# Selection lanes in a PSUM bank, and the root bias moved into the rectification: a two-stage graph network on one core

## The edit

The ring gets three banks in place of four, and the freed bank holds a copy of the lane numbers, which the compare of the selection matrices reads. The place of a tile in the ring becomes its number modulo 24, worked out by multiply and shift, once per direction. The root bias is kept as a column per layer, both halves of the lanes, and is added in the instruction that rectifies the turned rows; the addition to the untransposed rows, and the wait on it before they are stored, go.

```diff
-BANKS = 4
-PARAMETER_LOADS = 21
+BANKS = 3
+PARAMETER_LOADS = 24
...
-                ch.link(nc.vector.tensor_scalar(ring_i[:, :], ring_i[:, :], 8 * BANKS - 1, 6, ALU.bitwise_and, ALU.logical_shift_left))
+                ch.link(nc.vector.tensor_scalar(fours_i[:, :], ring_i[:, :], -(-65536 // (8 * BANKS)), None, ALU.mult))
+                ch.link(nc.vector.tensor_scalar(fours_i[:, :], fours_i[:, :], 16, None, ALU.logical_shift_right))
+                ch.link(nc.vector.tensor_scalar(fours_i[:, :], fours_i[:, :], -8 * BANKS, None, ALU.mult))
+                ch.link(nc.vector.tensor_tensor(ring_i[:, :], ring_i[:, :], fours_i[:, :], ALU.add))
+                ch.link(nc.vector.tensor_scalar(ring_i[:, :], ring_i[:, :], D, None, ALU.mult))
...
+        self.lanes = s.ps("lanes", [P, 512])
+        self.lanes_there = s.sem("lanes_there")
...
         self.nc.vector.memset(self.zeros[:, :], 0.0).then_inc(self.zeroed, 1)
+        self.nc.vector.tensor_copy(self.lanes[:, 0:P], self.k.lanes[:, :]).then_inc(self.lanes_there, 1)
+        dve.wait_ge(self.lanes_there, 1)
...
-        self.nc.vector.tensor_tensor(self.oh[:, at % 3], self.k.lanes[:, :].unsqueeze(1).to_broadcast([P, 8, P]),
+        self.nc.vector.tensor_tensor(self.oh[:, at % 3], self.lanes[:, 0:P].unsqueeze(1).to_broadcast([P, 8, P]),
...
-                    dve.wait_ge(root_read, 4 * g + 4)
-                    nc.vector.tensor_tensor(zt, zt, k.root_b[:, layer, :].unsqueeze(1).to_broadcast([P, J, D]), ALU.add).then_inc(z_made, 1)
...
-                    nc.vector.tensor_scalar(rows_t[:, g % 3, :], ps_t[:, g % 2 * 512:g % 2 * 512 + 512], 0.0, None, ALU.max).then_inc(kept, 1)
+                    nc.vector.tensor_scalar(rows_t[:, g % 3, :], ps_t[:, g % 2 * 512:g % 2 * 512 + 512], k.root_b[:, layer:layer + 1], 0.0, ALU.add, ALU.max).then_inc(kept, 1)
...
-                    sp.wait_ge(z_made, g + 1)
...
-                    load(k.root_b[:, l, :], a["L1_gnn_root_b"][l:l + 1, :].to_broadcast([P, D]))
+                    for twice in range(2):
+                        load(k.root_b[twice * D:(twice + 1) * D, l:l + 1], col(a["L1_gnn_root_b"][l, :]))
```

More of the change, by code:

```diff
@@ L867, in layer_steps @@
         root_read = s.sem("root_read")
-        z_made = s.sem("z_made")
         summed = s.sem("summed")
@@ L1573, in __init__ @@
         self.final_b = s.sb("final_b", [P, D])
-        self.root_b = s.sb("root_b", [P, LAYERS, D])
+        self.root_b = s.sb("root_b", [P, LAYERS])
         self.eps = s.sb("eps", [P, 1])
```

## The computation

```python
# x: 50000 x 64 nodes; src, dst: 25000 edges (dst sorted); all float32
h = max(layernorm(x), 0)
x = x + L0(h)        # segment mean of (h[src] + edge_attr) by dst, added to (1+eps)*h,
                     # two linear + batchnorm + relu steps
h = max(layernorm(x), 0)
x = x + L1(h)
def L1(x):           # N_LAYERS = 3
    xs = [x]; h = x
    for l in range(3):
        out1 = seg_mean((h @ lin1_w[l].T)[src], dst, n)
        out2 = seg_mean((h @ lin2_w[l].T)[dst], src, n)
        h = relu(h @ root_w[l].T + root_b[l] + out1 + out2)
        xs.append(h)
    return concat(xs, -1) @ final_w.T + final_b
```

## Where the time went without the edit

| what | value |
|---|---|
| time, median of 3 runs | 3878.38 us (3875.73 to 3881.05) |
| profiled execution: its own time / its span | 3883.04 us / 3881.2 us |
| mean granted TensorE clock | 0.733 of full speed |
| busy: TensorE, VectorE, GpSimd, ScalarE | 3065.8, 2447.8, 2123.2, 1175.5 us |
| L723 compare in the layers (VectorE) | 450 x 1226 ns |
| L958 root bias addition (VectorE) | 150 x 692 ns |
| L755 eviction of a tile in the layers (ScalarE) | 2400 x 330 ns |
| L758 clearing of a bank in the layers (ScalarE) | 300 x 590 ns |

### One profiled run, no edit

How to read it: one execution, slowest core, us unless ns; L and a number is a source line. 1 busy time by engine, 2 the same in 40 slices (tenths; PEclk the granted TensorE clock), 3 DMA queues, 4 the chain that set the end, 5 groups by cost and what they waited for, 6 DMA issues and landing times. The chain is left out here.

```text
span 3881.2 us, 57099 instructions
## 1 busy us (share of the span) xinstructions
PE 3065.8 (79%) x14649; PEld 2287.0 (59%) x14649; DVE 2447.8 (63%) x5072; ACT 1175.5 (30%) x3754; POOL 2123.2 (55%) x1771
## 2 busy tenths in 40 slices
PE   6660332788879989978578998978998997899888
PEld 1110000455554443266468888868888886888887
DVE  9980996555543336678635855862783784487376
ACT  0000220122222214366423443323343332334333
POOL 1000774888800000077568787728777764877874
PEclk9875555665655559978757977985995897698598
DMA  0001443222215435599614944851792683287275
GB/s 18 19 19 26 139 142 120 36 47 47 44 40 160 145 99 129 125 272 319 222 46 146 310 143 136 263 208 22 236 302 60 208 270 130 73 288 246 57 211 169
DMA packets 317980, 552.52 MB, mean 142 GB/s; under 512 B 89101, under 2 KB 89419, under 8 KB 317627
## 3 DMA queue, kind: packets, MB, share of 16 engines
q1 hardware_dynamic: 228155, 471.47, 36.5%
q0 software_dynamic: 78400, 52.30, 7.9%
q10 hardware_dynamic: 11200, 25.91, 2.4%
HBM read 267.89 MB, written 281.55 MB: 142 GB/s over the span
## 5 line engine op out<-in xcount | busy, mean ns | idle before, releaser
L770 POOL DMA_INDIRECT layer_msg<-m_tab,kept_other x1176 | 1386.3, 1179 | 535.6 <-issue 319.7
L745 PE MATMUL layer_ps_ring<-layer_msg,layer_oh 128*128 x7140 | 1122.3, 329 | 188.4 <-POOLq L56 126.3
L745 PEld LDWEIGHTS layer_ps_ring<-layer_msg,layer_oh 128*128 128x128 f32 x7140 | 1099.3, 244 | 244.6 <-issue 239.5
L723 DVE TENSOR_TENSOR layer_oh<-kept_lanes,kept_match 128x1024 f32<-128x1024 f32 x450 | 550.9, 1226 | 670.4 <-PE layer_ps_ring L745 669.4
L755 ACT ACTIVATE layer_mean<-layer_ps_ring,kept_inv 128x64 f32<-128x64 f32 x2400 | 525.1, 330 | 1249.6 <-PE layer_ps_ring L745 1248.1
L337 POOL DMA_INDIRECT sorted<-early_pay,early_spot x196 | 203.9, 1041 | 642.2 <-POOLq L93 582.7
L337 POOL DMA_INDIRECT sorted<-attr_attr,early_spot x196 | 193.7, 988 | 429.0 <-POOLq L93 369.5
L770 POOL DMA_INDIRECT msg_own<-h_tab,early_other x196 | 327.8, 1673 | 103.6 <-issue 57.9
L745 PE MATMUL edges_ps_ring<-msg_own,edges_oh 128*128 x1190 | 237.2, 386 | 80.3 <-DVE edges_oh L723 35.4
L745 PEld LDWEIGHTS edges_ps_ring<-msg_own,edges_oh 128*128 128x128 f32 x1190 | 226.9, 294 | 99.2 <-issue 99.1
L755 ACT ACTIVATE edges_mean<-edges_ps_ring,kept_inv 128x64 f32<-128x64 f32 x400 | 87.5, 330 | 429.4 <-PE edges_ps_ring L745 429.4
(11 more groups left out here) (247 smaller groups left out, 4243.1 us busy)
## 6 DMA issues: line engine op xcount, KB each, us to landing
layer_y<-y_tab SPq DMA_DIRECT2D x200, 256.0 KB, 4.6
m_tab<-layer_m SPq DMA_DIRECT2D x100, 512.0 KB, 4.4
layer_turned_in<-t_tab SPq DMA_DIRECT2D x150, 256.0 KB, 4.4
y_tab<-layer_y SPq DMA_DIRECT2D x150, 256.0 KB
z_tab<-layer_mean SPq DMA_DIRECT2D x150, 256.0 KB, 3.7
layer_z<-z_tab SPq DMA_DIRECT2D x150, 256.0 KB, 3.2
m_tab<-fin_m SPq DMA_DIRECT2D x50, 512.0 KB
t_tab<-layer_rows_t SPq DMA_DIRECT2D x100, 256.0 KB, 3.2
```

Of the source, the lines that this page charges most:

```text
L723: self.nc.vector.tensor_tensor(self.oh[:, at % 3], self.k.lanes[:, :].unsqueeze(1).to_broadcast([P, 8, P]), self.k.match[:, d, 8 * n:8 * n ...
L745: add = self.nc.tensor.matmul(self.ring[:, bass.ds(place, D)], self.oh[:, hot % 3, q, :], msg[:, bass.ds(chunk, D)], start=False, stop=Tru ...
L770: self.nc.gpsimd.indirect_dma_start(out=to(q), out_offset=None, in_=table, in_offset=bass.IndirectOffsetOnAxis(ap=index(q), axis=0), **({" ...
```

## Measured

The edit saved 2.1% of the run time.

The changed kernel takes 3795.11 us (median of 4 runs, 3791.18 to 3797.14) beside 3877.06 us before: ratio 0.9786, 95% interval 0.9772 to 0.9799. That is 82 us less, inside the predicted range, 57 us above the predicted time. The profiled execution has a span of 3793.0 us (3881.2 before).

The account below looks back on a forecast made before the run. GpSimd's gathers were taken to pace each layer's first pass and TensorE most of the second. Gains of 38 us a layer, 114 us in three, plus 26 us in the first aggregation made 140 us: 3738 us, range 3665 to 3825 us.

Parts of the forecast that it names:

- two gathers of the trace before: GpSimd gathers of 1.86 and 0.95 us: a compare with two SBUF operands holds a gather up, one reading PSUM does not.
- First pass over the chunks: Each layer's first pass, paced by GpSimd: 196 gathers fall from about 290 to about 247 us; 30 us a layer gained.
- TensorE takes over: First pass after the change: 75 steps and 50 root groups need some 240 us of TensorE, more at low clock.
- The bias addition's 104 us of VectorE: 150 deleted additions over two SBUF operands in the layers; VectorE's own 104 us of them lies off the path.
- Start of the second pass: Beginning of each layer's second pass, before TensorE paces it: 8 us a layer gained.
- The rest of the second pass: Most of each layer's second pass, taken as paced by TensorE; given no term in the sum.
- The first aggregation: Stage whose gathers with addition average 1673 ns and wait behind 75 more compares: 26 us gained.
- The way to the other side: With three banks TensorE may wait for ScalarE: 0.5 us at 350 banks, 175 us, ending at 3913 us; slower 0.07.

## Afterwards

### Why the prediction was right in its mechanism and too high in its gain

The main cause is shown. Putting the lane numbers into PSUM takes the compare's second SBUF operand away, and gathers that start during a compare are no longer held up: the mean gather fell from 1179 to 952 ns, and with the compare alone turned back to SBUF it was 1177 ns and the kernel took 3889.4 us, no gain left (ratio to before 1.001). The prediction read this from two gathers of the trace before, one of 1.86 us that starts in a compare with two SBUF operands and one of 0.95 us under operations with an operand in PSUM, and that reading held: before, 431 of the 1176 layer gathers began inside a compare and took 1.80 us in the median; after, 378 did, and none took more than 0.954 us. What lifts the mean after above 0.94 us is the second pass's addition of sums, which still has two operands in SBUF: 52 gathers began inside one, and the longest took 1.44 us.

The second cause of the outcome lies in the same change: with the bias addition put back and the lanes left in PSUM the kernel took 3775.1 us (ratio 0.9707), 20 us less than as changed, so the moved bias lost time.

The Trainium skill's page "SBUF — State Buffer", section "Who interferes with whom", says that a VectorE instruction with at most one SBUF input, outside the modes that use both of its ports, leaves GpSimd alone, and the 0.94 us of the gathers inside a compare after agree. The same section says that a VectorE instruction with two SBUF inputs contends with GpSimd instructions that read SBUF, but takes it, as inferred, that a `tensor_tensor` does not hold up GpSimd's descriptor generation; the 1.86 us before and the loss of the gain with SBUF lanes differ from the latter for these gathers, and the measurement decides.

The terms of the sum, against the two traces:

- First pass over the chunks (three layers, two passes each), 30 us a layer expected, 19 us measured (58.2 us over three layers). The part in which TensorE has only ring products (those that sum the gathered rows) gave 15 us and then ran into TensorE: 24 steps in one piece of 82.18 us at 3.42 us a step, where GpSimd's 2.6 gathers of 1.25 us a step would need 3.3 us. The prediction had said that TensorE takes over, "more where the clock is low"; it did not price that clock. Its 2.01 us a step was a row at the high clock, and 24 steps at 3.42 us are 34 us a layer more: a pass that it put at some 290 us before and 260 us after took 311 to 314 us and 292 to 294 us. The part with root products could give little: its 49 steps need 186 us by the prediction's own 2.01 us for eight pairs and 1.78 us for a root group, and it had taken 191 to 195 us before.
- The bias addition's 104 us of VectorE were called off the path, so taking it away was priced at nothing. That step failed. Without it the part of the first pass with root products takes 14 us more over the three layers (565.3 against 551.3 us), and an addition of zeros in its place brings the 14 us back (551.3 us); the bias tile at its old width, with the other tiles at their old addresses, does not (563.2 us). The move thus gave back about a seventh of what the compare brought. Some 10 of the 14 us are idle time of TensorE ahead of ring products (21 us as changed, 11 us with the zeros). Whether it is VectorE's later turn or the later store of the sums that helps TensorE is open: the addition of zeros restored both together.
- Start of the second pass, 8 us a layer expected, 13 us measured (40.2 us in all). GpSimd's lead at the end of the first pass is larger (by the last root product it has begun 233 or 234 of a layer's 392 gathers, 207 to 210 before), and it stays ahead: with no gathers at all in the second pass the kernel took 3795.7 us and this stretch kept its 90 us.
- The rest of the second pass was taken as unchanged: 6 us more over three layers, no more than it varies from kernel to kernel (678 to 687 us).
- The first aggregation, 26 us expected, gave 2.5 us. The prediction gives no working for it; 196 gathers times the 0.12 us by which the mean (1673 ns) lay above an undisturbed gather with addition (1.55 us) are 24 us, and that is GpSimd's time and not the stage's. The stage, from its first VectorE instruction to the first of the next, went from 486.1 to 483.6 us, and with lanes in PSUM in this stage alone the kernel took 3886.9 us (ratio 0.9995). The gathers did not set the end of the stage: the last of them starts 20 us sooner (1044.7 for 1064.7 us), and the last bank is cleared at the same time (1157.5 for 1157.1 us), as these rows show, first before, then after.

```profile
L770 POOL DMA_INDIRECT msg_own<-h_tab,early_other x196: 1538/1547/2582, 678.9 to 1064.7; - x196
...
L758 ACT COPY edges_ps_ring<-edges_zeros x50: 589/589/591, 707.6 to 1157.1; 128x512 f32<-128x512 f32 x50
```

```profile
L778 POOL DMA_INDIRECT msg_own<-h_tab,early_other x196: 1538/1547/1675, 682.5 to 1044.7; - x196
...
L766 ACT COPY edges_ps_ring<-edges_zeros x50: 589/589/590, 710.5 to 1157.5; 128x512 f32<-128x512 f32 x50
```

- Not in the sum: 3.6 us ahead of the first aggregation (that stage began at 678.4 us before and at 682.0 us after). With the three added parameter loads undone and the longer list arithmetic kept it began at 680.3 us, so each seems to have about half. Another 3.1 us lie between that stage and the layers, and were not traced further.

Of the 52 us between the forecast 140 us and the 88 us by which the spans differ, 31.8 us are the first pass, 23.5 us the first aggregation, 6.0 us the rest of the second pass and 6.7 us the stretches that were not in the sum; the start of the second pass gave 16.2 us more than its term.

The way to the other side, TensorE waiting for one of three banks (175 us), did not come: its waits that a cleared bank ended are 18.7 us before and 19.8 us after. Some bank waits may be booked under "issue" (41.5 and 52.0 us). With three banks, the moved bias and the lanes from SBUF the kernel took 3889.4 us, ratio 1.001 (0.9994 to 1.0027), so bank and bias together cost at most some 10 us where the gathers are slow. No run gave the fourth bank back with the lanes in PSUM; so the bank's price is bounded and not isolated.

### What to carry to other kernels

When GpSimd issues gathers, look in the timeline for those that take longer than the shortest, and for the VectorE instruction that ran when they began; one operand in PSUM freed them here at no cost to that instruction (1224 ns, 1226 before). Price the saving by the stage that waits for the gathers and by what the next engine needs at the clock that the rows grant it, not by the gathers' mean. An instruction that costs nothing on its own engine may still hold the others in step: take each half of a double change alone.

### What the runs showed of the hardware that was not expected

TensorE kept the low level through 87.0 us of work in an 89 us window of ring products (granted clock 0.52, 3488 to 3577 us of the trace after); in the kernel before it had been idle for 14 us of that stretch, at 0.53, and being idle for only 2 us did not raise the clock. In the window with root products ahead of it, in the same layer after, it had the high level nearly throughout:

```profile
3299.00:3488.00 189.00, 181.50 (x1176) 161.60 (x1175) 124.80 (x245) 78.72 (x305) 141.56 (x150) 0.99 0.87 284
```

A gather that also adds takes 1.55 us of GpSimd undisturbed, against 0.94 us for a plain one. And two operands in SBUF are not the only thing that holds a gather up. In the first aggregation a float16 compare, of one tensor in SBUF with a scalar per lane and written to SBUF, does it too; it is only short. The rows are those of a gather with addition and of the VectorE instruction inside which it began: before, the two-operand compare, and after, the float16 one.

```profile
981.65 2.58 POOL L770 DMA_INDIRECT msg_own<-h_tab,early_other  x1 [0.30 <-issue]
...
981.59 1.23 DVE L723 TENSOR_TENSOR edges_oh<-kept_lanes,kept_match 128x1024 f32<-128x1024 f32 x1 [3.51 <-PE edges_ps_ring L745]
```

```profile
987.16 1.68 POOL L778 DMA_INDIRECT msg_own<-h_tab,early_other  x1 [0.31 <-issue]
...
987.10 0.32 DVE L283 TENSOR_SCALAR edges_rank_oh<-early_iota,early_tile 128x400 f16<-128x400 f16 x1
```

Both gathers end 1.41 to 1.42 us after that instruction does (982.82 to 984.23 us, 987.42 to 988.84 us). After the change 21 gathers began inside such a float16 compare, and 13 of them were lengthened, by 0.13 us at most.
